# Second layer's probabilities turned by VectorE in 32x32 blocks and moved by transfers, in 13 of 16 batches

### Which function is being tuned?

```python
def _iterative_inv(mat, n_iter=6):
    I = jnp.eye(mat.shape[-1], dtype=mat.dtype)
    K = mat
    scale = 1.0 / jnp.max(jnp.sum(K, axis=-2), axis=-1)[..., None, None]
    V = scale * jnp.swapaxes(K, -1, -2)
    for _ in range(n_iter):
        KV = K @ V
        V = 0.25 * V @ (13.0 * I - KV @ (15.0 * I - KV @ (7.0 * I - KV)))
    return V
...
    X = kernel_1 @ _iterative_inv(kernel_2) @ (kernel_3 @ v)      # first attention
...
    scores = jnp.einsum('bhqd,bhkd->bhqk', q, k) / jnp.sqrt(jnp.float32(D_K))   # second attention
    scores = jnp.where(mask[:, None, :, :], scores, NEG_INF)
    attn = jax.nn.softmax(scores, axis=-1)
    x = jnp.einsum('bhqk,bhkd->bhqd', attn, v)
    x = x.transpose(0, 2, 1, 3).reshape(B, -1, N_HEADS * D_K)
    return x @ Wo.T + bo
...
x = x + _L0_xattn_ref(_layernorm(x, axis=-1), ctx_1024, ctx_1024, ...)
x = x + _L0_ffn_ref(_layernorm(x, axis=-1), ...)
x = x + _L1_xattn_ref(_layernorm(x, axis=-1), ctx_1024, ctx_1024, mask_BxSxS2_bf1, ...)
x = x + _L1_ffn_ref(_layernorm(x, axis=-1), ...)
```

### What was edited?

For the first 13 batches, VectorE transposes each 32x32 block of the probabilities in place of TensorE's transpositions and writes them into S, ordered by block of keys. Sixteen transfers within SBUF, of 32 rows by 2 KB each, then move block (a, k) to block (k, a) of P_T. The product with v reads each head as four runs of 32 elements. The final three batches keep TensorE's transpositions. Nearly all entries of the steady iteration's tables are new; below only those around the probabilities are shown.

```diff
@@ -174,6 +174,7 @@
         negmax1_ready, exp1_done = sem("negmax1_ready"), sem("exp1_done")
         rinv1_ready, P1_ready = sem("rinv1_ready"), sem("P1_ready")
         P1_T_ready, P1_T_copied = sem("P1_T_ready"), sem("P1_T_copied")
+        P1_blocks_turned, P1_blocks_moved = sem("P1_blocks_turned"), sem("P1_blocks_moved")
         X1T_ready, X1T_copied, proj1_ready, x3_ready = sem("X1T_ready"), sem("X1T_copied"), sem("proj1_ready"), sem("x3_ready")
         up1_ready, relu_done, hidden1_ready = sem("up1_ready"), sem("relu_done"), sem("hidden1_ready")
         down1_ready, down_weighted = sem("down1_ready"), sem("down_weighted")
@@ -244,6 +245,14 @@
 
             return ap.unsqueeze(1).broadcast_to([ap.shape[0], n, ap.shape[1]])
 
+        def by_block(t):
+
+            return t[:, :, :].rearrange("p h c -> p (h c)").rearrange("p (b x) -> p b x", b=4)
+
+        def turned_blocks(m, g):
+
+            return by_block(m.S).rearrange("p b (h t) -> p h b t", t=32)[:, GROUP * g:GROUP * (g + 1), :, :]
+
         def core_place(h):
 
             slot = h // 2
@@ -253,6 +262,8 @@
 
             if not (isinstance(count, int) and count <= 0):
                 engine.wait_ge(semaphore, count)
+
+        TURNED_BY_PE = B - 3
 
         block = ctx.enter_context(nc.Block())
 
@@ -332,38 +343,38 @@
...
-            "finish.out": (24,), "finish.xn_T": (32,), "finish.logits": (37,), "finish.up_gate": (39, 50,),
-            "finish.up_linear": (44, 66,), "finish.up_shared": (68,), "finish.down": (75,), "second.x_T": (4,),
-            "second.qkv": (5,), "second.scores": (9,), "second.P_T": (33, 40, 45, 48,), "second.P_v": (51,),
...
+            "finish.up_linear": (44, 64,), "finish.up_shared": (69,), "finish.down": (76,), "second.x_T": (3,),
+            "second.qkv": (5,), "second.scores": (9,), "second.P_v": (48,), "second.out": (49,), "second.xn_T": (56,),
...
-            "second.k": (3,), "second.exp": (12, 19, 22, 23,), "second.P_T": (37, 43, 47, 48,), "second.P_v": (51,),
...
+            "second.k": (6,), "second.exp": (9, 17, 23, 24,), "second.P_v": (45,), "second.xn_T": (55,),
...
-            "second.inverse_sum": (17, 18, 24, 43,), "second.x3": (51,), "second.logits": (63,), "second.gate": (63,),
...
+            "second.inverse_sum": (19, 20, 22, 26,), "second.turn": (25, 26, 29, 32,), "second.x3": (48,),
...
@@ -526,6 +537,14 @@
             def load_mask(p):
                 wait_prior(sp, scores1_copied, GROUPS * p)
                 sp.dma_start(second_layer[0].mask[:], mask_d[p]).then_inc(mask_loaded, 16)
+
+            def move_P1_blocks(p):
+                m = second_layer[0]
+                turned, moved = by_block(m.S), by_block(m.P_T)
+                sp.wait_ge(P1_blocks_turned, GROUPS * (p + 1))
+                for a in range(4):
+                    for k in range(4):
+                        sp.dma_start(moved[32 * k:32 * k + 32, a, :], turned[32 * a:32 * a + 32, k, :]).then_inc(P1_blocks_moved, 16)
 
             def spread_combine(p):
                 sp.wait_ge(combineT_ready, p + 1)
@@ -546,7 +565,7 @@
                 sp.wait_ge(x4_ready, p + 1)
                 sp.dma_start(out_d[p], second_layer[end].x4[:]).then_inc(out_stored, 16)
 
-            def during(c, has_before=True, has_finish=True, has_store=True):
+            def during(c, has_before=True, has_finish=True, has_store=True, has_move=True):
 
                 if has_before:
                     load_before(c + 2)
@@ -554,6 +573,8 @@
                 if has_finish:
                     load_finish(c)
                 load_mask(c - 1)
+                if has_move:
+                    move_P1_blocks(c - 2)
                 spread_combine(c - 1)
                 if has_store:
                     store(c - 2)
@@ -563,12 +584,12 @@
             load_before(1)
             load_before(2)
             load_finish(0)
-            during(1, has_store=False)
+            during(1, has_store=False, has_move=False)
             with sp.Fori(2, B - 2) as c:
                 during(c)
             load_second_end()
             during(B - 2, has_before=False)
-            during(B - 1, has_before=False)
+            during(B - 1, has_before=False, has_move=False)
             store(B - 2)
             store(B - 1, True)
             sp.wait_ge(out_stored, 16 * B)
@@ -605,13 +626,15 @@
                 if half:
                     last.then_inc(square_ready if phase == 0 else product_ready, 1)
 
-            def apply_transposed(out, u, m, head):
+            def apply_transposed(out, u, m, head, blocks=False):
 
 
                 for g in range(GROUPS):
                     for j in range(GROUP):
                         a = P * g + 32 * j
-                        last = mm(out[32 * j:32 * j + 32, 0:P], u[:, a:a + 32], m[:, head(g, j), :],
+                        h = head(g, j)
+                        moving = by_block(m)[:, :, 32 * h:32 * h + 32] if blocks else m[:, h, :]
+                        last = mm(out[32 * j:32 * j + 32, 0:P], u[:, a:a + 32], moving,
                                   start=(g == 0), stop=(g == GROUPS - 1))
                 return last
 
@@ -823,24 +846,25 @@
                     rows = slice(32 * g, 32 * g + 32)
                     mm(scores1_bank(g, end)[:, :], m.qT[rows, :], m.km[rows, :, :], start=True, stop=True).then_inc(scores1_ready, 1)
 
-            def transpose_P1(p, g, last, end):
+            def transpose_P1(p, g, end):
                 pe.wait_ge(P1_ready, GROUPS * p + g + 1)
                 if end:
                     pass
                 elif g >= 2:
-                    pe.wait_ge(P1_T_copied, GROUPS * p + g - 1)
-                elif last:
+                    pe.wait_ge(P1_T_copied, GROUPS * (p - TURNED_BY_PE) + g - 1)
+                else:
                     pe.wait_ge(scores1_copied, GROUPS * p + g + 3)
-                else:
-                    pe.wait_ge(exp0_done, GROUPS * (p + 3) + g + 1)
                 for j in range(GROUP):
                     made = turn(P_T_bank(g, end)[:, P * j:P * (j + 1)], second_layer[end].P[:, GROUP * g + j, :], ident)
                 made.then_inc(P1_T_ready, 1)
 
-            def apply_P1(p, end):
+            def apply_P1(p, last, end):
                 m = second_layer[end]
-                pe.wait_ge(P1_T_copied, GROUPS * p + GROUPS)
-                apply_transposed(second_bank(end), m.v, m.P_T, lambda g, j: GROUP * g + j).then_inc(X1T_ready, 1)
+                if last:
+                    pe.wait_ge(P1_T_copied, GROUPS * (p - TURNED_BY_PE) + GROUPS)
+                else:
+                    pe.wait_ge(P1_blocks_moved, 256 * p + 256)
+                apply_transposed(second_bank(end), m.v, m.P_T, lambda g, j: GROUP * g + j, blocks=not last).then_inc(X1T_ready, 1)
 
             def up1(p, i, end):
 
@@ -876,10 +900,10 @@
                     project_qkv1(p, end)
                 if h in at["second.scores"]:
                     scores1(p, last, end)
-                if h in at["second.P_T"]:
-                    transpose_P1(p, at["second.P_T"].index(h), last, end)
+                if last and h in at["second.P_T"]:
+                    transpose_P1(p, at["second.P_T"].index(h), end)
                 if h in at["second.P_v"]:
-                    apply_P1(p, end)
+                    apply_P1(p, last, end)
                 if h in at["second.out"]:
                     project_out(p, 1, end)
                 if h in at["second.xn_T"]:
@@ -1009,9 +1033,9 @@
                     g = at["second.exp"].index(h)
                     act.wait_ge(negmax1_ready, GROUPS * p + g + 1)
                     exp_heads(g, m.P, lambda j: m.S[:, GROUP * g + j, :], m.negmax, m.rowsum).then_inc(exp1_done, 1)
-                if h in at["second.P_T"]:
+                if last and h in at["second.P_T"]:
                     g = at["second.P_T"].index(h)
-                    act.wait_ge(P1_T_ready, GROUPS * p + g + 1)
+                    act.wait_ge(P1_T_ready, GROUPS * (p - TURNED_BY_PE) + g + 1)
                     activation(group(m.P_T, g), by(P_T_bank(g, end)[:, :], P), ACT.Copy).then_inc(P1_T_copied, 1)
                 if h in at["second.P_v"]:
                     act.wait_ge(X1T_ready, p + 1)
@@ -1298,6 +1322,12 @@
                     g = at["second.inverse_sum"].index(h)
                     dve.wait_ge(exp1_done, GROUPS * p + g + 1)
                     v.reciprocal(of_group(m.rinv, g), of_group(m.rowsum, g)).then_inc(rinv1_ready, 1)
+                if not last and h in at["second.turn"]:
+                    g = at["second.turn"].index(h)
+                    if g == 0:
+                        dve.wait_ge(exp1_done, GROUPS * p + GROUPS)
+                    dve.wait_ge(P1_ready, GROUPS * p + g + 1)
+                    v.transpose(out=turned_blocks(m, g), in_=group(m.P, g).rearrange("p h (b t) -> p h b t", t=32)).then_inc(P1_blocks_turned, 1)
                 if h in at["second.x3"]:
                     dve.wait_ge(x2_bo_ready, p + 1)
```

(51 more changed lines are left out.)

### Where does the old version spend its time?

How to read it: one execution, slowest core, us unless ns; L and a number is a source line. 1 busy time by engine, 2 the same in 40 slices (tenths; PEclk the granted TensorE clock), 3 DMA queues, 4 the chain that set the end, 5 groups by cost and what they waited for, 6 DMA issues and landing times.

```text
span 1098.4 us, 30597 instructions
## 1 busy us (share of the span) xinstructions
PE 1072.9 (98%) x11070; PEld 1014.5 (92%) x11070; DVE 806.0 (73%) x2401; ACT 691.3 (63%) x2148; POOL 345.2 (31%) x523
## 2 busy tenths in 40 slices
PE   7999999999999999999999999999999999999896
PEld 6999999899999989999998999999899998999685
DVE  3466678687877868788787777868777786876674
ACT  3757494774938567493856749486583947647433
POOL 3212332432433243242423323242332324313332
PEclk9999999999999999999999999999999999999998
DMA  4000000000000000000000000000000000000000
GB/s 158 8 4 10 21 13 21 14 21 12 20 2 10 19 13 19 12 10 13 10 19 13 19 6 7 21 10 19 13 19 5 8 25 5 19 9 21 4 4 3
DMA packets 31916, 18.15 MB, mean 17 GB/s; under 512 B 6016, under 2 KB 31616, under 8 KB 31744
## 3 DMA queue, kind: packets, MB, share of 16 engines
q1 hardware_dynamic: 31872, 17.56, 5.6%
HBM read 16.38 MB, written 1.17 MB: 16 GB/s over the span
## 4 chain that ended last, share of the span: by engine, by line
PE 94%; DVE 3%; ACT 1%; POOL 1%; issue 0%; DMA 0%; POOLq 0%; DVEq 0%; ACTq 0%
PE core_bank L602 27%; PE core_bank L604 26%; PE layer_bank L614 7%; PE pre_bank L678 5%; PE layer_bank L868 3%; PE layer_bank L855 3%; PE layer_bank L756 3%; PE layer_bank L743 3%; PE layer_bank L837 3%; PE layer_bank L764 2%; PE pre_bank L654 2%; PE layer_bank L643 2%; PE pre_bank L824 1%; ACT A L940 1%; PE core_bank L901 1%
## 5 line engine op out<-in xcount | busy, mean ns | idle before, releaser
L604 PE MATMUL core_bank<-F,EE 128*128 128x128 f32 x2560 | 338.5, 276 | 0.6 <-DVE F L1055 0.6
L604 PEld LDWEIGHTS core_bank<-F,EE 128*128 128x128 f32 x2560 | 312.7, 192 | 1.7 <-DVE F L1055 0.8
L602 PE MATMUL core_bank<-E_work 128*128 128x128 f32 x2048 | 272.6, 278 | 0.0
L602 PEld LDWEIGHTS core_bank<-E_work 128*128 128x128 f32 x2048 | 248.8, 192 | 14.7 <-issue 14.3
L930 ACT ACTIVATE EE<-core_bank 128x512 f32<-128x512 f32 x320 | 192.5, 618 | 51.0 <-PE core_bank L602 48.0
L1055 DVE SCALAR_TENSOR_TENSOR F<-E_work,core_bank 128x512 f32<-128x512 f32 x256 | 171.3, 675 | 70.3 <-ACT EE L930 68.3
L934 ACT ACTIVATE E_work<-core_bank 128x512 f32<-128x512 f32 x256 | 153.0, 616 | 21.4 <-PE core_bank L604 19.3
L934 ACT ACTIVATE E_last<-core_bank 128x512 f32<-128x512 f32 x64 | 38.2, 597 | 130.3 <-PE core_bank L604 130.1
L1377 POOL TENSOR_TENSOR A<-A,rinv 128x512 f32<-128x512 f32 x64 | 65.9, 1040 | 157.1 <-DVE rinv L1084 157.1
L940 ACT ACTIVATE P<-S,negmax 128x128 f32<-128x128 f32 x240 | 92.7, 391 | 4.8 <-DVE negmax L1296 4.8
L1111 DVE SCALAR_TENSOR_TENSOR E_first<-pre_bank,neg_scale,packed 128x128 f32<-128x128 f32 x244 | 71.4, 345 | 18.0 <-PE pre_bank L678 16.1
(11 more groups left out here) (267 smaller groups left out, 2140.0 us busy)
## 6 DMA issues: line engine op xcount, KB each, us to landing
combine_spread<-combine_dram SPq DMA_DIRECT2D x30, 256.0 KB, 3.8
packed<-weights_dram SPq DMA_DIRECT2D x1, 3577.0 KB, 11.9
x_pre<-x_dram SPq DMA_DIRECT2D x16, 64.0 KB, 1.8
ctxT_pre<-ctxT_dram SPq DMA_DIRECT2D x16, 64.0 KB, 1.8
x_post<-x_dram SPq DMA_DIRECT2D x16, 64.0 KB, 1.8
ctxT_post<-ctxT_dram SPq DMA_DIRECT2D x15, 64.0 KB, 1.8
combine_dram<-combineT SPq DMA_DIRECT2D x60, 2.0 KB, 1.4
out_dram<-x SPq DMA_DIRECT2D x15, 64.0 KB, 1.6
```

Source lines behind the costliest of these rows:

```text
L602: last = mm(out, src[:, hd, :], src[:, hd, :], start=True, stop=True)
L604: last = mm(out, EE[:, hd, :], F[:, hd, :], start=True, stop=True)
```

### What were the times without the change?

| | |
|---|---|
| time, median of 3 runs | 1100.2 us (1099.97 to 1100.48) |
| time of the profiled execution | 1100.16 us |
| its span | 1098.4 us |
| TensorE (PE) busy | 1072.9 us, 98% |
| VectorE (DVE) busy | 806.0 us, 73% |
| ScalarE (ACT) busy | 691.3 us, 63% |
| GpSimd (POOL) busy | 345.2 us, 31% |
| chain that ended last | PE 94%, DVE 3%, ACT 1%, POOL 1% |
| granted TensorE clock | 0.994 of full speed |

### What was predicted before the run?

TensorE was taken to bound the kernel: 1100.2 us less 23.0 for removed transpositions gives 1077.2, plus about 2 us for VectorE's later F and an occasional late transfer makes 1079 us, range 1075 to 1092.

### Faster or slower?

The kernel now needs 2.7% more time.

The changed kernel takes 1129.51 us (median of 4 runs, 1129.12 to 1130.64) against 1100.16 us for the kernel before: ratio 1.0266, 95% interval 1.0251 to 1.0282. It is slower by 29 us. The profiled execution's span is 1127.8 us (before: 1098.4).

What follows compares the result with a forecast made beforehand.

Steps and rivals of the forecast that it cites:

- takes about 8 to 11 us: Sixteen 64 KB transfers, 1 MB per batch: time estimated by differences between single landings of 2, 64 and 256 KB.
- should just land in time: Moved blocks before the product with v: turned near 541 us, product moved to about 550, some 9 us for the transfers.
- strongest way to the other side: Transfers need 12 us or more, TensorE stops 2 to 3 us in 13 batches, near 1108 us; chance of slower 0.14.
- the price of a late transfer: Before the product with v: TensorE stops 2 to 3 us per batch; about 2 us allowance includes an occasional late transfer.
- TensorE bounds the kernel: Steady stretch from 515 to 580 us: TensorE is busy for all of 65.00 us and waits for nobody.
- its transpositions lay on the path: Sixteen TensorE transpositions per batch, 1.77 us, removed in thirteen batches: 23.0 us, all on the path setting the end.
- 2 us of allowance: Added to the sum of 1077.2 us for VectorE's later F and an occasional late transfer, giving 1079 us.
- The VectorE transpositions: Four of 128x512 per batch at 675 ns each, 2.7 us; VectorE comes to about 53 of 63 us, off the path.
- some 9 us from the last turned block to the product: Time the transfers have per batch, from blocks turned near 541 us to the product with v at about 550.
- The strided read of the moved blocks: In the product with v on TensorE: counted as free.

### Why was the prediction wrong?

The prediction was 1079 us (1075 to 1092); measured were 1129.5 us, on the other side of 1100.2.

**Main cause: sixteen transfers are sixteen issues on one queue.** Each issue takes 0.63 us of SyncE's queue, with 64 KB per transfer and with 32, and 0.62 us with 256. They stand one behind the other, so the last one starts 9.5 us after the first and its data land 2.0 us later, 11.5 us in all. TensorE reaches the product with v after 8.9 us and waits, 33.5 us in 13 batches. With four transfers of the same 1 MB in all, which leave out the exchange between partitions, the issues took 2.49 us, the wait was gone and the kernel took 1082.2 us, faster than before. With half the bytes in sixteen transfers the wait stayed (31.8 us) and it took 1130.4 us.

**The step that failed** is the estimate that 1 MB "takes about 8 to 11 us" and "should just land in time". It was made from landing times of single transfers of 2, 64 and 256 KB, that is from bytes, with nothing for issuing. What was measured is fifteen issues of 0.63 us and one landing of 2.0 us, 11.5 us. That the estimate's upper end comes near this is chance, since half the bytes took 11.3 us. (That end is also a little low: the line through 64 and 256 KB gives 3.8 + 768 x 2.0 / 192 = 11.8 us.) The page before had no row for an issue, but the trace before has some:

```profile
528.95 0.33 SPq L520 DMA_DIRECT2D ctxT_post<-ctxT_dram  x1
553.97 1.72 SPq L534 DMA_DIRECT2D combine_dram<-combineT  x4
556.74 1.27 SPq L539 DMA_DIRECT2D combine_spread<-combine_dram  x2
```

These are 0.33 us for one transfer of 64 KB, 0.43 each for four of 2 KB and 0.64 each for two of 256 KB. By them sixteen issues are estimated at 5.3 to 10.2 us, and only the upper end tells of the wait. The prediction's strongest way to the other side, a wait of 2 to 3 us per batch and a time near 1108 us, had the wait and its size right; it named neither the issues behind it nor the clock.

**The second step that failed** is that the price of a late transfer was counted as the wait alone. In 8 of 13 batches TensorE was granted half clock after the wait and lost 1.7 us more, 13.6 us together. With useless matmuls through the wait, and the data as late as ever, the kernel took 1117.1 us, 12.4 us less. The parts add up: 1082.2 us without the wait, plus 33.5 of waiting, plus 13.6 of low clock is 1129.3 us; measured 1129.5. So close a fit is partly chance, as the run with useless matmuls gave back 1.2 us less than 13.6, and from start to start a wait is about 0.2 us longer than its row says.

**Right, and at three quarters of its size:** that TensorE bounds the kernel and that its transpositions lay on the path. Without the wait the kernel was 17.4 us faster than before, of 23.0 counted (the sum had given 1077.2 us, 1079 with 2 us of allowance; 1082.2 came). Small gaps take part of the difference. One is seen with four transfers as in the changed kernel, ahead of the first projection of the first layer's front (L654):

```profile
519.62 1.50 PE L624 MATMUL core_bank<-F,EE 128*128 128x128 f32 x12
521.25 0.48 PE L654 MATMUL pre_bank<-xT_pre,packed 128*128 128x128 f32 x2
```

Twelve core instructions take 1.63 us to the next start where 12 x 0.111 = 1.33 us is their pace, so 0.30 us per batch. The rest of it was not taken apart. The VectorE transpositions were counted at 0.675 us and took 0.684. That there would be some 9 us from the last turned block to the product was right too: 554.46 to 563.40 us is 8.9. The strided read of the moved blocks was counted as free and is: 32 instructions from start to start take 1.01 us with it and 1.01 without.

**A short issue can still set the end.** An issue took 0.63 us against a landing of 2.0 us, but landings overlap and issues do not. The Trainium skill, "DMA: Bandwidth & Descriptors", "Issuing engines are not separate DMA queues", calls the sequencer's time for initiating a transfer usually small beside the transfer. For one transfer that is so here; for sixteen in a row the issues set the end, and the measurement decides. The Trainium skill, "DMA: Bandwidth & Descriptors", "Rules for kernel authors", says to join many small transfers into one and that under 64 KB one mostly pays overhead. The trace agrees for transfers of 32 KB, and at 64 KB it was no different: the sixteen issues took 10.08 and 10.09 us.

**What stays open.** Whether the change pays with fewer issues and the blocks in their places, or with the issues shared between two queues, was not run; the kernel with four transfers leaves the exchange between partitions out. With all sixteen transfers and the product with v set four of the batch's 80 half-slots later the wait for blocks was gone, yet the kernel took 1117.9 us, and 1110.1 us once GpSimd's last group of A also stood ahead of the normalisation of x3. New waits stood behind the first: on GpSimd for A, which it normalises for the first layer's attention (17.2 us), and then on VectorE for F, which it makes for the core (13.4 us). About half of what keeps the last of these above 1082.2 us was not traced. So the late blocks, with the clock behind them, explain the measured slowdown, but moving the product does not by itself give the gain.

### What carries over to other kernels?

Count transfers, and not only bytes: in a row of equal transfers on one queue the last issue starts after all the others, and one landing follows (15 x 0.63 + 2.0 us here). Read the issue time from the queue's timeline, not from the column "to landing". Where TensorE is the bound, a wait can cost more than its length: here 33.5 us of waits cost 12 to 14 us more in clock. So look at the granted clock behind a new wait before explaining the time. When work on a full schedule is moved later, follow every engine's program order behind it: a piece that is ready may stand behind one that is not.

### What did the runs show of the hardware?

An issue on SyncE's queue took 0.63 us for 32 rows of 2 KB, 0.63 for 32 rows of 1 KB and 0.62 for 128 rows of 2 KB within SBUF, but 0.43 for 16 rows of 128 bytes to DRAM and 0.33 for 128 rows of 512 bytes from DRAM (that one by itself and not in a row). What sets it was not measured.

A VectorE instruction that squares 128x512 elements, both inputs in SBUF (the same tile twice), took 1.38 us while GpSimd ran a multiplication on SBUF operands (571.37 to 572.75, GpSimd 570.93 to 572.20), against 0.68 for the next one of that size without it. GpSimd had begun first. In the kernel before, where the squaring had begun first (501.60, GpSimd 501.76), it took 0.68 us and GpSimd's instruction 1.66. The Trainium skill, "SBUF — State Buffer", "Who interferes with whom", says that a VectorE instruction with two SBUF inputs contends with a GpSimd instruction that reads SBUF; the trace agrees. It is one of the things that make a schedule move worse than its instructions' durations add up to.
